# A macaron transformer block on eight cores: the third turn's routing spread anew over the last four head pairs, and the first turn's expert weights broadcast into two banks from step 8

**Trace summary.** The page is one execution under the profiler, slowest core; times in us unless marked ns, Lnnn a source line. Parts: engine busy times, 40 slices in busy tenths (PEclk is TensorE's granted clock), DMA queues, the critical chain, the costliest instruction groups (busy, mean ns, idle before and its releaser), DMA issues.

```text
span 412.0 us, 5834 instructions; the slowest of 8 cores (402.5 to 412.0 us)
## 1 busy us (share of the span) xinstructions
PE 379.5 (92%) x1797; PEld 233.7 (57%) x1797; DVE 267.5 (65%) x770; ACT 204.5 (50%) x495; POOL 178.0 (43%) x150
## 2 busy tenths in 40 slices
PE   5989899998987999999999999997959999999996
PEld 3544356665644555555555555653626567776773
DVE  1584469538876677757777468675675355887465
ACT  3452112455455766655666477562644344544442
POOL 1329100365754384443444247606400166662751
PEclk9989999999999999999999999999896999999999
DMA  6940000591000000000101010030270000000000
GB/s 150 281 133 2 0 0 2 115 327 69 2 0 0 28 27 27 26 27 1 27 27 27 27 27 26 3 103 27 49 231 29 0 2 0 1 2 25 1 2 25
DMA packets 7278, 19.35 MB, mean 47 GB/s; under 512 B 1648, under 2 KB 2416, under 8 KB 6992
## 3 DMA queue, kind: packets, MB, share of 16 engines
q1 hardware_dynamic: 6096, 15.63, 13.1%
q0 software_dynamic: 432, 3.15, 2.3%
q10 hardware_dynamic: 720, 0.20, 0.2%
HBM read 15.24 MB, written 3.74 MB: 46 GB/s over the span
## 4 chain that ended last, share of the span: by engine, by line
PE 46%; DVE 12%; POOL 8%; issue 6%; ACT 3%; DMA 2%; DVEq 0%; SPq 0%; POOLq 0%; ACTq 0%
PE misc_ps L747 7%; PE gate_or_scores L701 3%; PE up_or_scores L701 3%; PE weights_or_transposed L724 3%; PE qk_ps L454 3%; PE misc_ps L760 2%; DVE swapped L1410 2%; PE out_or_transposed L454 2%; DMA inv_bc<-inv_scratch 2%; POOL hidden_lo L1061 2%; POOL swapped L1137 2%; PE gate_or_scores L454 2%; PE up_or_scores L454 2%; PE out_or_transposed L455 2%; PE out_or_transposed L456 2%
## 5 line engine op out<-in xcount | busy, mean ns | idle before, releaser
L1061 POOL TENSOR_TENSOR hidden_lo<-hidden,hidden_hi 128x512 fp32r<-128x512 f32 x44 | 58.6, 1332 | 69.8 <-ACT hidden_hi L920 69.0
L914 ACT ACTIVATE hidden<-gate_or_scores 128x512 f32<-128x512 f32 x60 | 35.8, 598 | 77.6 <-PE gate_or_scores L456 64.4
L1366 DVE TENSOR_TENSOR hidden<-hidden,up_or_scores 128x512 f32<-128x512 f32 x60 | 40.9, 684 | 40.0 <-PE up_or_scores L456 32.3
L1137 POOL TENSOR_TENSOR swapped<-swapped,rot_q 128x512 f32<-128x512 f32 x16 | 20.5, 1283 | 63.9 <-DVE swapped L1410 63.9
L747 PE MATMUL misc_ps<-e_cols,v 128*64 128x512 f32 (+3 forms) x256 | 38.9, 444 | 6.4 <-DVE e_cols L1426 4.6
L1345 DVE TENSOR_TENSOR hidden<-hidden,weights_or_transposed 128x512 f32<-128x512 f32 x57 | 38.7, 680 | 7.1 <-PE weights_or_transposed L586 7.1
L1418 DVE CUSTOM_DVE_ANT_0 gate_or_scores<-gate_or_scores,mask 128x256 f32<-128x256 f32 (+2 forms) x64 | 29.7, 515 | 6.0 <-PE gate_or_scores L701 5.4
L1418 DVE CUSTOM_DVE_ANT_0 up_or_scores<-up_or_scores,mask 128x256 f32<-128x256 f32 (+2 forms) x64 | 29.7, 515 | 5.1 <-PE up_or_scores L701 4.3
L920 ACT CAST hidden_hi<-hidden 128x512 fp32r<-128x512 f32 x51 | 31.0, 614 | 3.3 <-PE out_or_transposed L456 2.1
L982 ACT COPY e_cols<-out_or_transposed 128x512 f32<-128x512 f32 x32 | 18.9, 589 | 27.2 <-PE out_or_transposed L724 27.2
L970 ACT ACTIVATE e_rows<-up_or_scores,neg_max 128x512 f32<-128x512 f32 (+2 forms) x48 | 23.9, 510 | 15.3 <-DVE neg_max L1418 15.3
(11 more groups left out here) (215 smaller groups left out, 891.6 us busy)
## 6 DMA issues: line engine op xcount, KB each, us to landing
inv_bc<-inv_scratch SPq DMA_DIRECT2D x32, 128.0 KB, 2.9
stage<-in_w_ffn SPq DMA_DIRECT2D x2, 768.0 KB, 15.4
stage<-in_w_attn SPq DMA_DIRECT2D x3, 512.0 KB, 7.9
w_split_scratch<-w SPq DMA_DIRECT2D x2, 768.0 KB, 13.3
w_split_scratch<-w SPq DMA_DIRECT2D x1, 1536.0 KB, 15.5
w<-w_split_scratch POOLq DMA_DIRECT2D x2, 768.0 KB, 5.9
w<-w_split_scratch POOLq DMA_DIRECT2D x1, 1536.0 KB, 10.9
stage<-in_w_ffn SPq DMA_DIRECT2D x2, 576.0 KB, 11.6
```

The source lines that it names most:

```text
L914: nc.scalar.activation(hidden_at(k)[:], gate_ps[k % 2][:], ACT.Silu).then_inc(silu_done, 1)
L1061: tt(lo[:], hidden_at(k)[:], hi[:].bitcast(F32), ALU.subtract).then_inc(lo_up, 1)
L1137: tt(swapped[kind][:], swapped[kind][:], rot[kind][:, T:], ALU.mult).then_inc(sin_up, 1)
L1366: nc.vector.tensor_mul(h[:], h[:], up_bank(k)[:]).then_inc(up_used, 1)
```

**Starting point.**

- time, median of 2 runs: 415.02 us (412.76 to 417.27)
- profiled execution: time / span of the slowest core: 413.84 us / 412.0 us
- spans of the cores: 402.5 to 412.0 us, clock 0.982 to 0.998
- busy: TensorE / VectorE / ScalarE / GpSimd: 379.5 (92%) / 267.5 (65%) / 204.5 (50%) / 178.0 us (43%)

**Computes.**

```python
x = x + 0.5 * ffn(layernorm(x))          # x: 16 x 512 x 128, float32
x = x + attention(layernorm(x))          # 16 heads of 64, rotary q and k, causal
x = x + 0.5 * ffn(layernorm(x))

def ffn(x):                              # 32 experts of 64 in 4 groups, plus a shared one of 128
    scores = sigmoid(x @ gate_w.T)
    choice = scores + gate_bias
    # the 2 best groups by the sum of their two best, then the 8 best experts in them
    w = scores of the 8 / their sum * 2.5
    return sum over the 8 of w_e * mlp_e(x) + mlp_shared(x)   # mlp: silu(x wg) * (x wu), then wd
```

**Change tried.** The first weighted step of turn 0 becomes 8 instead of 10, with two weighted products to a step instead of three (in turn 3 too, from step 5 on). In the first layer's first turn the broadcast weights alternate between two banks; the second tile's norm moves out of one of them, and its variance from step 5 to step 8. Steps 11 and 12 use split matmuls, for which GpSimd splits chunk 4 before chunk 5. In attention, GpSimd's `scores_of(2)` goes from the front of head pair 12 to its end, `mask_groups(2)` from head pair 15 to 14, and the pieces of `routing(2, ...)` move as shown.

```diff
-FIRST_WEIGHTED = {0: 10, 3: 5}
-CATCH_UP = 3
+FIRST_WEIGHTED = {0: 8, 3: 5}
+CATCH_UP = 2
...
-CHUNK_ORDER = (1, 2, 0, 3, 5, 4)
+CHUNK_ORDER = (1, 2, 0, 3, 4, 5)
...
-WHOLE_GATES = (0, 6, 7, 8, 9, 10, 11, 12)
+WHOLE_GATES = (0, 6, 7, 8, 9, 10)
...
+        def wbc_bank(k):
+            return (wbc_ps, qk_ps)[k % 2] if k < STEPS else wbc_ps
...
-        norm_ps = (misc_ps, qk_ps, misc_ps, misc_ps, misc_ps, misc_ps)
-        var_ps_at = [qk_ps[:, 0:SUB]] * 3 + [up_ps[1][:, SPARE:SPARE + SUB], gate_ps[1][:, SPARE:SPARE + SUB],
+        norm_ps = (misc_ps, misc_ps, misc_ps, misc_ps, misc_ps, misc_ps)
+        var_ps_at = [qk_ps[:, 0:SUB], misc_ps[:, 0:SUB], qk_ps[:, 0:SUB],
+                     up_ps[1][:, SPARE:SPARE + SUB], gate_ps[1][:, SPARE:SPARE + SUB],
                                             qk_ps[:, 0:SUB]]
...
                     if n < 2:
                         pe.wait_ge(x_loaded[n], 16)
+                        need(pe, logits_taken, n)
...
                     if n == 1:
                         pe.wait_ge(centered, n + 1)
+                        pe.wait_ge(w_t_up, 1)
...
                     if r == 0:
                         pe.wait_ge(consts, 16 * len(LATER))
+                        pe.wait_ge(centered, 2)
...
-                        if g == 0:
-                            pe.wait_ge(up_used, FIRST_WEIGHTED[0])
...
-                    need(pe, hidden_up, routed(k) - 1)
-                    nc.tensor.matmul(wbc_ps[:], sel_expert[:, (p - 1) * P:p * P], w_t[g % 2][:],
+                    if (g, p) == (0, 2):
+                        pe.wait_ge(up_used, FIRST_WEIGHTED[0] - 1)
+
+                    need(pe, hidden_up, routed(k) - (2 if k < STEPS else 1))
+                    nc.tensor.matmul(wbc_bank(k)[:], sel_expert[:, (p - 1) * P:p * P], w_t[g % 2][:],
...
-                        if p == 5:
+                        if p == FIRST_WEIGHTED[0]:
                             var_mm(1)
...
                         if p == 6:
+                            chunk_low(CHUNK_ORDER[4])
                             rstd_step(1)
                             diag_step(1)
-                            chunk_low(CHUNK_ORDER[4])
                             chunk_low(CHUNK_ORDER[5])
...
                     if m == 12:
                         pool.wait_ge(v_ps, V_CHUNKS)
                         bring_back(2)
-                        scores_of(2)
                     if m == 14:
                         pool.wait_ge(proj_ps, 2 * HEAD_PAIRS)
                         bring_back(0)
                         bring_back(1)
-                    if m == HEAD_PAIRS - 1:
                         mask_groups(2)
                     if m + 2 < HEAD_PAIRS:
                         rotate(2 * (m + 2))
...
                         rotate(2 * (m + 2) + 1)
+                    if m == 12:
+                        scores_of(2)
...
-                        if p == 6:
+                        if p == FIRST_WEIGHTED[0] + 1:
                             take_var(1)
...
                     inverse(m)
+                    if m == 12:
+                        routing(2, 2, 2)
+                    if m == 14:
+                        routing(2, 9, 13)
                     if more:
                         maxima(m + 1, 0)
                     if m > 0:
                         take_o(m - 1)
-                    if m == 14:
-                        routing(2, 3, 8)
                     if m == HEAD_PAIRS - 1:
-                        routing(2, 14, 22)
+                        routing(2, 23, 25)
...
-                    if m == HEAD_PAIRS - 1:
-                        routing(2, 23, 25)
                     if m % BURST == 0 and m > 0:
                         add_result(m // BURST - 1)
                     if m == 11:
                         routing(2, 0, 1)
-                    if m == 12:
-                        routing(2, 2, 2)
-                    if m == 14:
-                        routing(2, 9, 13)
                     take_unit(m, 4)
...
                     take_unit(m, 5)
+                    if m == 13:
+                        routing(2, 3, 8)
+                    if m == 14:
+                        routing(2, 14, 22)
```

More of the change, by code:

```diff
@@ L1344, in weigh @@
                     h = hidden_at(j)
-                    nc.vector.tensor_mul(h[:], h[:], wbc_ps[:]).then_inc(hidden_up, 1)
+                    nc.vector.tensor_mul(h[:], h[:], wbc_bank(j)[:]).then_inc(hidden_up, 1)
                 def hidden_low(j):
```

**After the run.** The kernel now needs 3.2% less time.

The changed kernel takes 403.23 us (median of 11 runs, 402.02 to 403.87). Its ratio to the kernel before, over runs taken on the same chip, is 0.9676, with a 95% interval of 0.9645 to 0.9708: faster by 3.2%. That ratio puts the kernel before at 403.23 / 0.9676 = 416.7 us, so 13.5 us went. The two profiled executions lie closer together: 413.84 and 402.37 us, with spans of 412.0 and 400.6 us on the slowest core.

What follows compares the result with a forecast made beforehand. TensorE, 92% busy, was taken to set the pace, so its waits and low clock count. About 5 us in the first turn plus 8 at attention's end made 13, 11 expected to survive: 404 us, range 398 to 411.

Steps and rivals of the forecast that it cites:

- the 0.6 us of cost: End of attention: the moved routing, landing in VectorE's waiting time and after head pair 14's last copies, may cost 0.6 us.
- First turn: Waits at the variance and broadcasts go, split passes save, the clock dips less, some returns as a wait: about 5 us.
- the second tile's variance: First turn: moved from step 5 to step 8, where ScalarE's squares are long done, it saves TensorE 1.8 us.
- a second bank: First turn: takes the broadcast off its wait for VectorE's read, three times about 0.85 us; 2.5 us gained.
- the split steps: First turn, steps 11 and 12: three split passes instead of two-pass whole matmuls, about 0.6 us less.
- the clock: First turn: TensorE's clock, 0.79 from 24 to 32 us, should dip less, worth 1 us.
- End of attention: Shorter TensorE waits at head pair 14 and a higher clock, less a possible routing cost: together about 8 us.
- the 1.88 us wait: End of attention: GpSimd stands still until VectorE's reciprocal and rotates head pair 14 late, costing TensorE 1.88 us.
- The wait of 4.21 us for the last copies: Head pair 14: routing put before the last copies holds them back; of TensorE's 4.21 us about 3.1 go.
- The late inverse sums: End of attention: sums still late behind the weights' return may keep head pair 14 from moving up; 11 of 13 us survive.
- The clock: 3 us at the end of attention: The clock, 0.84 over these 30 us, falls after each wait to 1.2 GHz; shorter waits give back about 3 us.
- The strongest way to the other side: Early weighted steps bunch on VectorE, moved routing delays the maxima, new waits lower the clock; kernel ends at 416 us.

**Why the prediction was right, and where its steps were not.**

The forecast was 404 us, from 5 us in the first turn and 8 us at the end of attention, 11 of 13 to survive; the kernel took 403.23 us, ratio 0.9676 (0.9645 to 0.9708). The absolute time came out closer than the gain: 11 us were taken off 415.0 us, but the ratio puts the kernel before at 416.7, and 13.5 us went. Part of the close hit is luck, as is that two terms with a wrong cause came out near the right sum. (The terms named add up to 5.4 us in the first turn and, with the 0.6 us of cost, to 7.4 in attention, and not to 8; the total is 13 either way.)

The main cause of the outcome is that TensorE's waits went in two places, and with them the low clock behind them. The stretch from the first gate matmul to the second turn's weights fell from 58.3 to 52.25 us (mean of the cores), the one from the third turn's router to its weights from 49.3 to 41.6. With the attention part alone the latter was 42.1 us, with the first stretch as before, and the kernel took 408.9 us. With the first turn's part alone the former was 52.26 us and the kernel took 409.2 us; the stretch in attention, with its code as before, then was 47.1 us.

**First turn: 5 us forecast, 6.05 measured on the mean, with one wrong reason.** The forecast moved the second tile's variance behind ScalarE's squares (1.8 us), let a second bank end the waits at the broadcasts (2.5 us), and counted on the split steps and the clock. The wait for the squares is gone: the variance matmul now follows the broadcast without idle time. TensorE's timeline after, from steps 8 and 10:

```profile
33.97 0.38 PE L592 MATMUL weights_or_transposed<-w_t,sel_expert 96*128 96x512 bf16 x1
34.19 0.95 PE L486 MATMUL misc_ps<-mean_col,sq 128*128 128x1 f32 x8
...
38.73 0.38 PE L592 MATMUL weights_or_transposed<-w_t,sel_expert 96*128 96x512 bf16 x1
...
39.81 0.38 PE L592 MATMUL qk_ps<-w_t,sel_expert 96*128 96x512 bf16 x1
```

So are the three waits of 0.85 us at the broadcasts, but the second bank, to which the forecast gave 2.5 us, was not needed for that: with all broadcasts in one bank again this stretch took 52.63 us, 0.38 more. What suffices is that no step holds three weighted products any more, so that a matmul of 0.86 us stands between two broadcasts while VectorE reads the bank. On the three cores whose clock had not fallen here before, the stretch took 56.6 us; there the gain is 4.3 us, of which a 1.2 us wait for the squares and 2.55 us at the broadcasts are read from the trace; the 0.5 us left fit the 0.6 forecast for the split steps, which no run shows by themselves. What the other cores gained beyond that goes with a longer wait for the squares (up to 3.2 us) and with the clock, which now stays at full: on the slowest core 1.00 from 24 to 32 us, instead of 0.79.

**End of attention: 8 us forecast, 7.7 measured, with half of the largest wait's term put down to the wrong cause.** GpSimd rotates head pair 14 in time, as forecast, and the 1.88 us wait is gone on every core; with GpSimd's scores piece and VectorE's reciprocal put back in their old places, it returned and the stretch grew by 4.2 us on the mean. The wait of 4.21 us for the last copies of head pair 14 was put down to VectorE's routing in front of them, of which 3.1 us were to go. With that routing put back in the changed kernel, the wait was 1.55 to 1.77 us on six cores of eight, and the stretch grew by 3.2 us, which includes late weights. The rest was the transfer of the inverse sums of head pair 13, for which VectorE stood 2.67 us on the slowest core before it could start that routing; the forecast knew this wait, but counted it as one that would stay. The trace puts it down to TensorE's lower clock: the matmuls ahead of VectorE's copy of the sums then ran at half speed, and the read of the sums was issued only 0.29 us ahead of the return of the weights, 2.36 MB. The timeline of all engines before, core 7 and core 5: the read of the sums on the sync queue, GpSimd's return, and VectorE's product that needs the sums.

```profile
294.05 1.07 SPq L417 DMA_DIRECT2D inv_bc<-inv_scratch  x2
294.34 1.12 POOL L1145 DMA_DIRECT2D w<-w_split_scratch  x2
302.42 0.69 DVE L1442 TENSOR_TENSOR stage<-misc_ps,inv_bc 128x512 f32<-128x512 f32 x1 [2.67 <-DMA inv_bc<-inv_scratch]
...
288.88 1.07 SPq L417 DMA_DIRECT2D inv_bc<-inv_scratch  x2
290.04 1.12 POOL L1145 DMA_DIRECT2D w<-w_split_scratch  x2
294.20 0.69 DVE L1442 TENSOR_TENSOR stage<-misc_ps,inv_bc 128x512 f32<-128x512 f32 x1
```

On core 5 the clock stayed at full, the read went out 1.16 us ahead of the return, and the sums were there; its wait for the copies was 1.55 us and its stretch 46.27 us, against 4.21 and 51.95 us on core 7. All eight cores before agree: on the four whose clock fell the lead was 0 to 0.29 us and VectorE waited 1.7 to 4.2 us, on the four others it was 1.15 to 1.26 us and VectorE waited at most 0.4 us. The test of this: with nothing changed in the kernel before but the return held until those sums had landed, the wait for the copies was 1.55 or 1.56 us on all eight cores, although the clock fell on all of them.

The Trainium skill, "DMA: Bandwidth & Descriptors", section "Rules for kernel authors", says that transfers issued from different engines run on the same 16 DMA engines and interleave. The trace agrees in so far as the read issued by the sync engine took longer beside GpSimd's return: a median of 6.4 us in that stretch before, against 2.9 us over the kernel.

**The late inverse sums, on which the forecast took off 2 us: right in kind, wrong in place.** The sums of head pair 13 were feared to keep head pair 14 from moving up. They came in time, as the read now goes out 1.15 to 1.26 us ahead of the return on every core. Those of the next two head pairs are late. On all engines' timeline after, core 3:

```profile
286.87 1.07 SPq L420 DMA_DIRECT2D inv_bc<-inv_scratch  x2
288.02 1.12 POOL L1151 DMA_DIRECT2D w<-w_split_scratch  x2
292.74 0.68 DVE L1448 TENSOR_TENSOR stage<-misc_ps,inv_bc 128x512 f32<-128x512 f32 x1
...
293.63 0.27 SPq L416 DMA_DIRECT2D inv_scratch<-inv_t  x1
299.10 1.07 SPq L420 DMA_DIRECT2D inv_bc<-inv_scratch  x2
```

The write of head pair 14's sums, 4 KB, goes out at 293.63, in the middle of the return, and only at 299.10 can the read follow. On the eight cores VectorE then waits 0.5 to 2.6 us, and the split of the weights, placed behind that product, holds TensorE for 0 to 1.6 us. Head pair 15's sums are copied out by VectorE behind the split, so their transfer starts late as well: VectorE waits 3.3 to 3.8 us, and TensorE 1.7 to 2.2 us, for the third turn's first products. This second wait was in no term of the forecast; before, and with the routing put back, it was about 0.5 us. It is most of what the new order gives back in the stretch from the third to the fourth turn's weights, 1.7 us on the mean: on the five cores at full clock that stretch takes 56.9 us, against 55.5 us on six cores before. On cores 1, 5 and 7 the clock falls behind the wait, and the stretch takes 58.3 to 58.9 us. TensorE after, from the end of the wait on:

```profile
core 1: us, PE busy (x), PEclk, DMA share, GB/s
304.00:310.00 6.00, 5.66 (x12) 0.72 0.00 0
...
core 3: us, PE busy (x), PEclk, DMA share, GB/s
311.00:317.00 6.00, 5.86 (x19) 1.00 0.00 0
```

**The clock: 3 us at the end of attention, right in sign, but not "after each wait".** Before, in the 11 us that begin at the wait of 1.88 us for GpSimd, the clock was 0.84 on cores 0, 2, 6 and 7 and 1.00 on cores 1, 3, 4 and 5. The windows of cores 7 and 5 before:

```profile
core 7: us, PE busy (x), PEclk, DMA share, GB/s
284.50:295.50 11.00, 9.12 (x49) 0.84 0.00 0
...
core 5: us, PE busy (x), PEclk, DMA share, GB/s
280.50:291.50 11.00, 9.13 (x60) 1.00 0.09 23
```

The three cores that kept the full clock to the end (3, 4 and 5) took 46.3 to 48.3 us for the stretch, the four whose clock fell behind the wait (to 0.50 from 289 to 291 us on core 7, the 1.2 GHz level) 49.8 to 53.0. On core 1 it fell only later, and the stretch took 48.0. So the waits and what stood behind them were worth about 5.4 us (mean of those three, 47.0, to 41.6 after), and the clock with the late sums that it brings another 4.2 us on the four others (51.2), 2.2 us on the mean of the eight, where the forecast had 3. With the first turn's part alone, attention as before, the same wait lowered the clock on no core, and the stretch was 47.1 us on the mean of the eight. The Trainium skill, "TensorE: Matmul & The Clock Gate", section "What's actually happening", describes the gate's window as free-running, so that one kernel meets it at another point in each run; the trace agrees in so far as one and the same wait lowered the clock on four of eight cores.

**Small terms.** With the moved routing TensorE's wait for ScalarE's copies at head pair 14 goes from 0.61 to 0.93 us, where 0.6 was allowed; with the routing put back it is 0.62. TensorE's list of waits after has none for the first routing weights, where 0.5 was allowed. The stretch between the two places grew by 0.74 us. It varies by up to 3.5 us from core to core within one kernel, with waits of up to 3.2 us for the attention weights; why it grew was not tried.

The strongest way to the other side was that products bunch on VectorE and new waits lower the clock again, so that both gains are eaten. The first turn shows none of it: its longest wait is 0.23 us, and the clock is 1.00 from 24 to 32 us. At the end of attention it came in part: the new waits are 2.2 us at most, and behind the second one the clock fell on the three cores named. On the slowest core of the profiled execution it stayed at full, so little of this shows in its time.

**What to carry to other kernels.**

A long wait can have two causes in a row: here 1.55 us of instructions placed ahead, and on the slowest core 2.67 us of a transfer late because of a wait earlier on. Compare the cores of one profile before you price it; one whose clock did not fall shows the first cause alone. Here a small transfer that a chain waits for came in time when it was issued over 1 us ahead of the bulk transfer. Holding the bulk back for one of them only moved the wait to the next; holding it back until none is left to come was not tried.

Where three dependent products on one buffer stand in a row, spreading them between other work can do what a second buffer was meant to do; try the one without the other.

**What the runs showed that was not expected.**

- The same wait of 1.88 us lowered the clock on four cores of eight before, on three of eight with the scores piece put back, on all eight when the weights' return was held, and on none with the first turn's part alone.
- Before, a small read issued 0 to 0.29 us ahead of a return of 2.36 MB kept VectorE waiting 1.7 to 4.2 us (four cores); issued 1.15 to 1.26 us ahead, at most 0.4 us (the four others).
- A write of 4 KB that went out within the return kept the read behind it waiting for 5.2 us on the slowest core: in the changed kernel the read is issued 3.1 to 5.5 us after such a write, and 1.2 to 1.3 us after the write ahead of the return.
- With its waits gone, the first turn takes 52.24 to 52.26 us on every core, where before the cores differed by 5.4 us.
- The new wait for the third turn's first products lowered the clock on cores 1, 5 and 7 (2.20, 2.09 and 1.71 us) and not on the five others (1.77 to 2.05 us): in these runs the length of a wait of this size did not decide it.
